# More filler matmuls in the opening and a new spacing of splits, statistics and fills in a four-block cross-attention kernel

### Which function is being tuned?

```python
x = block0(x, ctx, mask)      # GQA: 32 query heads, 8 key heads, head size 16; softmax; out @ Wo + bo + x; layer norm
x = block1(x, ctx, mask)      # the same with its own weights
x = block2(x, ctx, mask2)     # gated: a = layernorm(ctx); 16 heads of 32; x + tanh(gate) * (attention @ Wo.T)
res = x                       # block3: two attentions of 16 heads of 128, each with one appended key and value
h = layernorm(x); x = res + cross_attention(h, ctx, wq1, bq1, wk1, bk1, wv1, bv1, wo1, bo1, bias_k1, bias_v1)
h = layernorm(x); x = x + cross_attention(h, ctx, wq2, ...)
h = layernorm(x); out = x + (gelu(h @ w_fc1 + b_fc1) @ w_fc2 + b_fc2)      # 512 -> 2048 -> 512
```

### Which lines change?

Five things change. `keep_busy` gets 4 more products after the first queries, 4 after the first stacked keys (none stood there) and 7 between the first two scores and the first transposition (none stood there). In g0, every third step from 10 on takes no split. Two small copies of scaled biases on ScalarE go from steps g0 9 and 10 to 2 and 3. The statistics of the context on VectorE go from steps g0 12, 13, 14 to 12, 14, 16, and the power on GpSimd that needs them from 15 to 17. In `ROOM`, b1 1, g1 31, m 15, b3 1 and w0 15 take more fills (276 more in the plan's units), and the 13 steps of w1 take 262 each in place of 300.

```diff
--- before.py
+++ after.py
@@ -50,14 +50,14 @@
 COST = {"K": 38, "V": 49, "q": 38, "mk": 63, "mv": 86, "a": 25}
 
 ROOM = {("g0", s): 40 for s in range(8, 31)} | {("g0", 31): 110}
-ROOM |= dict(zip([("b1", k) for k in range(4)], (150, 340, 110, 380)))
-ROOM |= {("g1", s): 40 for s in range(32)} | {("g1", 0): 80, ("g1", 31): 70}
+ROOM |= dict(zip([("b1", k) for k in range(4)], (150, 430, 110, 380)))
+ROOM |= {("g1", s): 40 for s in range(32)} | {("g1", 0): 80, ("g1", 31): 110}
 ROOM |= dict(zip([("b2", k) for k in range(4)], (220, 420, 180, 620)))
-ROOM |= {("m", s): 80 for s in range(15)} | {("m", 15): 110}
-ROOM |= dict(zip([("b3", k) for k in range(5)], (160, 380, 160, 620, 230)))
-ROOM |= {("w0", s): 350 for s in range(15)}
+ROOM |= {("m", s): 80 for s in range(15)} | {("m", 15): 150}
+ROOM |= dict(zip([("b3", k) for k in range(5)], (160, 410, 160, 620, 230)))
+ROOM |= {("w0", s): 350 for s in range(15)} | {("w0", 15): 76}
 ROOM |= dict(zip([("b4", k) for k in range(4)], (560, 160, 620, 240)))
-ROOM |= {("w1", s): 300 for s in range(13)}
+ROOM |= {("w1", s): 262 for s in range(13)}
 
 
 LENGTH = {"p": 5.0, "g0": 1.25, "g1": 1.2, "m": 2.2, "w0": 5.0, "w1": 4.6, "f": 4.0}
@@ -201,6 +201,7 @@
     split, late = {step: [] for step in steps}, {step: [] for step in steps}
     cap = {"g0": 1, "g1": 1, "m": 1, "b1": 4, "b2": 3, "b3": 4, "b4": 4, "w0": 3, "w1": 3, "f": 3}
     cap |= {("b1", 3): 0, ("b2", 3): 0, ("b3", 1): 1, ("b4", 1): 0, ("f", 0): 2}
+    cap |= {("g0", s): 0 for s in range(10, NH) if s % 3 == 1}
     at_step, split_end, loads, landed = at["g0", 3], [], [], 17.5
 
     def load(ready, kind, name, first):
@@ -660,7 +661,7 @@
                 context_norm(s - 19)
             if step == ("g0", 28):
                 add_bias(0)
-            if step == ("g0", 15):
+            if step == ("g0", 17):
                 pool.wait_ge(nat_var, 1)
                 pool.tensor_tensor(nat_rstd[:], nat_rstd[:], minus_half[0:KT], ALU.pow).then_inc(nat_rstd_made, 1)
             if step in (("b1", 1), ("b2", 1)):
@@ -833,8 +834,8 @@
                     queries(0, 1)
                 if step == ("g0", 6):
                     stack_keys(0, 2)
-                if step in (("g0", 9), ("g0", 10)):
-                    act.activation(bq_s[:, 16 * s - 144:16 * s - 128], vecs[:, WIDE + 64 * s - 576:WIDE + 64 * s - 560], ACT.Copy, scale=SCALE3)\
+                if step in (("g0", 2), ("g0", 3)):
+                    act.activation(bq_s[:, 16 * s - 32:16 * s - 16], vecs[:, WIDE + 64 * s - 128:WIDE + 64 * s - 112], ACT.Copy, scale=SCALE3)\
                        .then_inc(scaled_bias, 1)
                 if step == ("g0", 26):
                     second_keys()
@@ -1224,7 +1225,7 @@
             if phase == "p":
                 if s == 0:
                     first_queries(0)
-                    keep_busy(T[0], 6)
+                    keep_busy(T[0], 10)
                 elif s == 1:
                     first_keys(0)
                 elif s == 2:
@@ -1232,13 +1233,16 @@
                     stack_queries(0, (0, 1))
                     keep_busy(R, 2)
                     stack_keys(0, (0, 1))
+                    keep_busy(R, 4)
             elif phase in ("g0", "g1"):
                 i = int(phase[1])
                 G = NH * i + s
                 if s == 0:
                     score(G)
                     score(G + 1)
-                    if i:
+                    if i == 0:
+                        keep_busy(R, 7)
+                    else:
                         fill(step, 0, 2)
                         score(G + 2)
                         fill(step, 2)
@@ -1511,8 +1515,8 @@
                     stack_keys(0, 3)
                 if step == ("g0", 4):
                     take_values()
-                if step in (("g0", 12), ("g0", 13), ("g0", 14)):
-                    context_statistics(s - 12)
+                if step in (("g0", 12), ("g0", 14), ("g0", 16)):
+                    context_statistics(s // 2 - 6)
                 if s == NH - 1:
                     invert_all(i)
                     probs_turned(G)
```

### What does the profiler show before the change?

The page is one execution under the profiler, slowest core; times in us unless marked ns, Lnnn a source line. Parts: engine busy times, 40 slices in busy tenths (PEclk is TensorE's granted clock), DMA queues, the critical chain, the costliest instruction groups (busy, mean ns, idle before and its releaser), DMA issues.

```text
span 422.5 us, 7621 instructions; the slowest of 8 cores (419.0 to 422.5 us)
## 1 busy us (share of the span) xinstructions
PE 404.6 (96%) x2740; PEld 329.4 (78%) x2740; DVE 217.4 (51%) x551; ACT 202.8 (48%) x509; POOL 131.8 (31%) x138
## 2 busy tenths in 40 slices
PE   7798899999999999999999999999999999998996
PEld 7487778676787467777888898897888888787894
DVE  2267766547674536625544465463375445456121
ACT  1347966239676016774154534544333453454350
POOL 5514981505002300265322221223231222228111
PEclk9779999999999999999999999999999999999999
DMA  7584295204900607032752322255374423139600
GB/s 168 170 212 158 89 316 188 102 0 132 327 9 0 200 0 265 1 102 101 232 211 89 133 99 101 99 196 204 101 237 162 131 89 102 57 113 324 251 2 22
DMA packets 9993, 58.03 MB, mean 137 GB/s; under 512 B 1330, under 2 KB 2367, under 8 KB 3940
## 3 DMA queue, kind: packets, MB, share of 16 engines
q1 hardware_dynamic: 9380, 54.75, 39.3%
q10 hardware_dynamic: 576, 2.79, 2.2%
HBM read 57.29 MB, written 0.25 MB: 136 GB/s over the span
## 4 chain that ended last, share of the span: by engine, by line
PE 83%; DVE 4%; ACT 3%; issue 3%; POOL 3%; DMA 2%; SPq 0%; ACTq 0%; DVEq 0%; POOLq 0%
PE bank L969 16%; PE bank L966 13%; PE bank L917 12%; PE bank L908 8%; PE bank L1104 7%; PE bank L1091 5%; PE bank L1147 5%; PE bank L945 2%; PE bank L1172 2%; DMA ctx_raw<-ctxT 2%; PE bank L1119 2%; PE bank L1080 2%; PE bank L943 2%; PE bank L1067 2%; PE bank L996 2%
## 5 line engine op out<-in xcount | busy, mean ns | idle before, releaser
L569 POOL TENSOR_TENSOR w_l<-stage,w_h 128x512 fp32r<-128x512 f32 x73 | 96.8, 1339 | 260.1 <-ACT w_h L692 259.9
L692 ACT ACTIVATE w_h<-stage 128x512 fp32r<-128x512 f32 x112 | 64.7, 621 | 3.0 <-ACT v_raw L793 1.8
L1104 PEld LDWEIGHTS bank<-ident,probs 112*125 112x125 f32 (+1 forms) x336 | 49.0, 176 | 17.3 <-ACT probs L740 5.3
L1381 DVE CUSTOM_DVE_ANT_0 probs<-bank,mask_b 112x375 f32<-112x375 f32 x80 | 42.9, 546 | 35.2 <-PE bank L1080 21.8
L1104 PE MATMUL bank<-ident,probs 112*125 112x112 f32 (+1 forms) x336 | 54.7, 271 | 4.0 <-ACT probs L740 2.3
L917 PEld LDWEIGHTS bank<-xt,raw 128*128 128x128 f32 x480 | 55.9, 192 | 2.6 <-ACT xt L703 0.7
L740 ACT ACTIVATE probs<-probs,neg_max 112x375 f32<-112x375 f32 x80 | 48.0, 601 | 20.0 <-DVE neg_max L1381 19.7
L917 PE MATMUL bank<-xt,raw 128*128 128x112 f32 x480 | 56.5, 275 | 0.5 <-ACT xt L703 0.5
L744 ACT ACTIVATE probs<-bank,neg_max 112x376 f32<-112x376 f32 x32 | 18.4, 575 | 53.5 <-DVE neg_max L1384 53.5
L966 PE MATMUL bank<-ctx_h,w_l 128*128 128x376 f32 x128 | 32.4, 361 | 0.1
L1335 DVE TENSOR_TENSOR w_l<-stage,w_h 128x512 fp32r<-128x512 f32 x39 | 28.3, 765 | 7.3 <-ACT w_h L692 7.2
(11 more groups left out here) (147 smaller groups left out, 645.1 us busy)
## 6 DMA issues: line engine op xcount, KB each, us to landing
stage<-w SPq DMA_DIRECT2D x28, 1024.0 KB, 6.0
raw<-raw SPq DMA_DIRECT2D x19, 1024.0 KB, 9.5
rows_b<-rows ACTq DMA_DIRECT2D x4, 672.0 KB, 4.7
raw<-raw SPq DMA_DIRECT2D x3, 512.0 KB, 3.9
ctx_raw<-ctxT SPq DMA_DIRECT2D x2, 375.0 KB, 9.2
k_raw<-nat SPq DMA_DIRECT2D x1, 750.0 KB
rows_b<-rows SPq DMA_DIRECT2D x1, 672.0 KB, 10.7
raw<-raw SPq DMA_DIRECT2D x2, 256.0 KB, 8.6
```

The costliest lines, as they stand in the source:

```text
L569: pool.tensor_tensor(unit_parts(name)[1][:, c], stage[UNIT[name] % 2][:, c], unit_parts(name)[0][:, c], ALU.subtract).then_inc(w_lo_pool, 1)
L692: act.activation(unit_parts(name)[0][:, c], stage[UNIT[name] % 2][:, c], ACT.Copy).then_inc(w_hi, 1)
L1104: last = pe.transpose(T[G % 2][0:n, c * L:(c + 1) * L], probs[:, G % 4, c * n:(c + 1) * n], ident[0:L, 0:L])
L1381: vec.tensor_tensor_reduce(probs[:, G % 4, 0:S], SB[G % 2][0:L, 0:S], m[:], scale, FLT_MAX, ALU.add, ALU.min, neg_max[:, G:G + 1]).then_in ...
```

### What were the times without the change?

| | us |
|---|---|
| median of 3 runs | 423.25 (423.12 to 424.87) |
| the profiled execution | 424.42 |
| its span on the slowest core, core 1 | 422.5, mean granted clock 0.986 |
| spans of cores 0, 2, 3, 4 | 420.1, 419.0, 419.7, 420.9 |
| their granted clocks | 0.991, 0.996, 0.996, 0.991 |
| spans of cores 5, 6, 7 | 419.3, 420.1, 419.7 (0.995, 0.996, 0.996) |
| TensorE busy on core 1 | 404.6 (96%) |
| VectorE, ScalarE, GpSimd busy | 217.4, 202.8, 131.8 |

### What was predicted before the run?

TensorE was taken to bound the kernel, 404.6 of 422.5 us. 423.25 - 1.5 - 0.5 - 0.4 = 420.85, put at 421.1 us as another core may be slowest; 8 times in 10 between 419.2 and 423.4.

### Faster or slower?

New time over old: 1.0035, so close to no change.

The changed kernel takes 424.72 us (median of 20 executions, 423.99 to 428.3), the kernel before 423.29 us (20 executions, 421.82 to 428.57). The ratio is 1.0035, with a 95% interval of 1.0019 to 1.0052: slower by a third of a per cent.

The account below looks back on a forecast made before the run.

Parts of the forecast that it names:

- the redistributed fills: Fills only move; they can win idle time, of which two waits for normed rows show 0.8 us together; put at 0.4 us.
- Spare products in the opening: Added products should stop the clock falling after 15 us, giving core 1 back up to 3.3 of 4.95 us, likely 2.5.
- two gaps overfilled by 1.0 us: Products before the first scores and first transposition exceed idle time by 0.45 and 0.6 us, about 1.0 us in all.
- 1.5 us for the opening: Net gain on core 1 from the spare products; full-clock cores lose up to 1 us, hidden by slack.
- Spaced splits and moved statistics: In g0, spaced splits and statistics may save 0.5 us of waits for exponentials.
- The strongest way to end slower: Clock falls anyway as context and weight waits stay; overfill and products at 0.50 cost 2 us; 425.5 us with w1's waits.
- The other half of it: w1, with fewer fills, waits for its exponentials; counted within the 425.5 us, no separate size.

### Why was the prediction wrong?

The prediction was 421.1 us, faster by 0.5%, with 419.2 to 423.4 as its range; the kernel took 424.72 us, slower by 0.35%. The direction failed in one step, the fills; several other steps held in part. The time is that of the slowest of eight cores. Below, a full-clock core is one whose mean granted clock is 0.998 or more; the others, at 0.996 or less, are said to have fallen. None lies between.

**The main cause: the redistributed fills.** Fills are the parts of the wide attentions' keys and values that are multiplied ahead of time, in earlier steps. The prediction said that they only move, and that more of them where TensorE waited for normed rows could win 0.4 us. It counted room and did not ask which bank each fill lands in and who empties it. The fills alternate between two PSUM banks. With more room in steps m 15 and b3 1 (the end of the gated block and its layer norm, the third of the kernel), the keys of head 15 begin before the third norm's rows are transposed, in the bank that still holds head 13's; VectorE copies those out only behind the norm in its program, at 194.66 us, though their product was ready at about 191 us. TensorE idles 2.16 us. The copy of 0.60 us follows the norm's last operation without a gap. The Trainium skill, page "DVE: scalar operands, raw-bit mode, write accounting and state across instructions", section 5, says that VectorE's queue is one in-order queue; the trace agrees, as the copy did not pass the norm in those 3.7 us.

- With ScalarE emptying that one bank, and all else as changed, the wait was gone and a full-clock core took 418.1 us in place of 420.25. The kernel took 422.4 and 421.17 us in two comparisons, ratios 0.9964 (0.9925 to 1.0003) and 0.9974 (0.9944 to 1.0004).
- With the fills alone put back as before, the kernel took 421.31 us, ratio 0.9953 (0.9935 to 0.9971).
- With the redistributed fills alone added to the kernel before, it took 426.89 us, ratio 1.01 (1.0064 to 1.0136).

The gain that was forecast for the fills exists where the bank is free: with ScalarE emptying it, a full-clock core takes 418.1 us with the redistributed fills and 418.7 with the fills as before, 0.6 us less where 0.4 was forecast.

**The wait costs twice.** After 2.16 us of idleness TensorE's granted clock fell on some cores: 0.66 from 195 to 200 us on core 0, where matmuls that took 0.84 us took 1.17 and 1.46. In 20 executions 90 of 160 cores fell and take 422.0 us at the median, the others 420.25, and every execution has at least one that fell. So of the 3.4 us between this kernel and the one with the fills put back about 1.6 us are the wait, net of what the fills gain (a full-clock core went from 418.7 to 420.25 us), and about 1.75 us the fall (from 420.25 to 422.0). With the wait kept but filled by 8 spare products, 3 of 56 cores fell. The time of that kernel, 425.0 us and ratio 1.0034 (0.999 to 1.0078), does not show the gain: four of its seven executions have one core that was slow for a reason that isn't known. The Trainium skill, page "TensorE: Matmul & The Clock Gate", Part 1, says that the gate goes by how busy TensorE has been recently, and these counts agree.

**Spare products in the opening: they kept the clock up, and that was not sufficient.** The prediction said that they would keep the clock up after 15 us, at the price of two gaps overfilled by 1.0 us. The clock was 1.00 from 10 to 25 us on all eight cores, where core 1 had shown 0.67, 0.84 and 0.50 before. The overfill was nearer 0.5 us: a full-clock core takes 418.7 us with the products alone, against 418.2 us in the few full-clock cores of the kernel before. But a typical core had taken 420.0 us, so it won over 1 us. The kernel with the products alone still took 423.75 us, ratio 0.9998 (0.9972 to 1.0025), because one core in ten lost its clock elsewhere. In one such core a split waited 1.71 us for its weights on ScalarE, the exponential behind it came late, and TensorE idled 2.92 us at 38 to 41 us. In another TensorE waited 1.82 us for its first weights, ahead of the added products, and the clock was 0.79 from 10 to 15 us. The prediction's 1.5 us for the opening reaches the time only if all eight cores keep their clock.

**Spaced splits and moved statistics: 0.5 us was forecast from shorter waits for exponentials.** That wait did shrink, from 1.1 to 0.5 us, and the wait for turned probabilities from 0.9 to 0.4. But GpSimd now does a split between two parts of the context's norm, and TensorE's wait for that norm grew from 0.39 to 1.30 us, a cost that the prediction doesn't have. Full-clock cores took 418.7 us with or without this part of the change. With it and the spare products the kernel took 421.31 us and none of 32 cores fell, where 8 of 80 fell with the products alone; that the spacing protects against a late exponential is possible and not shown. No run here undid it alone.

**The strongest way to end slower** was named as falls in the opening that stay, with 425.5 us. The time came near that number for another reason: in the traced execution no core fell in the opening. Falls there after a wait for weights did stay on single cores of other runs, as above. The other half of it, that the last wide heads with fewer fills would wait for exponentials, didn't show: TensorE was busy for 78.1 of the 80 us from 310 to 390 us on core 2, against 77.6 before.

### What carries over to other kernels?

When filler work is moved into a gap, follow the buffer as well as the time: list which bank each piece writes, which engine frees it, and what stands ahead of that copy in the engine's order. A gap before a norm was here the wrong place to need a buffer from the engine that computes the norm. On eight cores look at how many core executions lose their clock and not only at one trace: a cause that struck one core in ten touched 6 of 10 executions.

### What did the runs show of the hardware that was not expected?

- An idle time of 2.16 us in a dense stretch was followed by a lower granted clock on some cores and not on others of the same execution: cores 0, 1 and 3 had 0.91 over 195 to 215 us, the other five stayed at 1.00, with the same program and the same wait.
- A fall cost about 1.75 us of span (422.0 against 420.25 us at the median), nearly as much as the wait of 2.16 us that brought it on. Eight spare products of 0.24 us each in that wait brought the cores that fell from 90 of 160 down to 3 of 56.
